# Extra matmuls on the adjacency table between the stages of a GIN layer

## What was changed

It adds matmuls with the first 125 columns of the table as the stationary and its first 512 columns as the moving operand. They write to bank 7, which nothing reads, and wait for nothing of their own. Per layer there are 58: 4 behind each half of the node product and 4 more before the wait for the parts, 14 ahead of the first narrow product, one behind each of its pieces and 12 behind the last, one behind each piece of the second, and 6 at the end.

```diff
         @block.tensor
         def _(eng):
+            def keep_clock(times):
+                for _ in range(times):
+                    eng.matmul(ps[0:P, 7, 0:512], adj[:, 0, 0:P], adj[:, 0, 0:512], start=True, stop=True)
+
             eng.wait_ge(s_merge, 1)
...
                     ins.then_inc(s_y, 1)
+                    keep_clock(4)
+                keep_clock(4)
                 eng.wait_ge(s_parts, l * 2 + 2)
...
+                keep_clock(14)
                 for j, c0, cw in PIECES:
                     eng.wait_ge(s_h[0], l * NP + j + 1)
                     eng.nop(nofuse=True)
                     eng.matmul(ps[0:GH, j, 0:cw], w2l, h[:, c0:c0 + cw], start=True, stop=True).then_inc(s_z[1], 1)
+                    keep_clock(1)
+                keep_clock(12)
                 for j, c0, cw in PIECES:
                     eng.wait_ge(s_h[1], l * NP + j + 1)
                     eng.matmul(ps[:, j, 0:cw], w3l, h[:, c0:c0 + cw], start=True, stop=True).then_inc(s_x, 1)
+                    keep_clock(1)
+                keep_clock(6)
```

## The program it belongs to

```python
def _bn(x, g, b):
    m = jnp.mean(x, axis=0)
    v = jnp.var(x, axis=0)
    return g * (x - m) * jax.lax.rsqrt(v + BN_EPS) + b
for l in range(L):
    S = jax.ops.segment_sum(X[src], dst, num_segments=N_NODES)
    Z = (1.0 + eps[l]) * X + S
    h = jax.nn.relu(_bn(Z @ W1[l].T + b1[l], g1[l], bt1[l]))
    h = jax.nn.relu(_bn(h @ W2[l].T + b2[l], g2[l], bt2[l]))
    X = h @ W3[l].T + b3[l]
```

## Baseline

| what | value |
|---|---|
| median of three runs | 3327.85 us (3322.54 to 3328.25) |
| time of the profiled execution | 3326.77 us |
| its span | 3325.0 us |
| TensorE busy in the span | 2503.7 us, 75% |
| mean granted TensorE clock | 0.71 of full |
| clock granted from 540 to 560 us (narrow products of one layer) | 0.50 |
| clock granted from 580 to 600 us (aggregation) | 1.00 |

### Its profile

One profiled execution on the slowest core, in us unless ns is written; L12 is line 12 of the kernel. 1 busy time (PEld: TensorE's weight loads), 2 busy tenths in 40 slices (PEclk: granted clock), 3 DMA queues, 4 the chain that ended last, 5 costly groups with the idle time before them and its releaser, 6 DMA issues. The chain is left out here.

```text
span 3325.0 us, 49218 instructions
## 1 busy us (share of the span) xinstructions
PE 2503.7 (75%) x9732; PEld 1555.0 (47%) x9733; DVE 1720.4 (52%) x5128; ACT 861.0 (26%) x2011; POOL 1355.1 (41%) x1326
## 2 busy tenths in 40 slices
PE   3677688885666666667799798889875877877787
PEld 1233444445566655664454344445433444444444
DVE  7999422223455454553426625643663555555555
ACT  1333133330111111110111211031122444544453
POOL 2100000002555555552377187347714555555550
PEclk9999777786555555555899899989985555555556
DMA  0000000003333323332111011011122111111110
GB/s 8 3 0 0 21 0 0 0 0 96 83 86 84 84 81 83 85 86 63 28 17 17 6 15 17 9 12 17 17 70 68 46 45 45 46 46 46 45 46 29
DMA packets 198946, 129.02 MB, mean 39 GB/s; under 512 B 137259, under 2 KB 182107, under 8 KB 197746
## 3 DMA queue, kind: packets, MB, share of 16 engines
q0 software_dynamic: 40224, 60.17, 8.2%
q1 hardware_dynamic: 152745, 59.97, 7.2%
q10 hardware_dynamic: 5803, 7.08, 0.8%
HBM read 107.59 MB, written 13.34 MB: 36 GB/s over the span
## 5 line engine op out<-in xcount | busy, mean ns | idle before, releaser
L1532 PE MATMUL ps<-adj,small 125*128 (+1 forms) x3150 | 633.0, 357 | 0.0
L1257 POOL DMA_INDIRECT edge_rows<-pay,small x425 | 513.7, 1209 | 129.2 <-issue 129.2
L1706 POOL DMA_INDIRECT adj<-h_rows,adj x416 | 397.2, 955 | 341.4 <-DVE adj L1771 208.2
L924 POOL DMA_INDIRECT work<-p_rows,small x416 | 396.1, 952 | 343.8 <-DVE work L1002 199.7
L1532 PEld LDWEIGHTS ps<-adj,small 125*128 125x128 bf16 x3150 | 311.9, 99 | 276.3 <-issue 14.6
L1081 PE MATMUL ps<-work 128*128 x1024 | 303.4, 451 | 113.3 <-DVE work L983 76.8
L1877 PE MATMUL ps<-adj 128*128 128x125 f32 x928 | 279.3, 454 | 144.6 <-DVE work L1781 125.4
L1092 PE MATMUL ps<-small,work 128*128 128x64 f32 x1024 | 252.8, 402 | 151.3 <-issue 151.0
L1877 PEld LDWEIGHTS ps<-adj 128*128 128x128 f32 x928 | 214.9, 322 | 298.2 <-issue 275.5
L1092 PEld LDWEIGHTS ps<-small,work 128*128 128x128 f32 x1024 | 242.8, 327 | 169.9 <-issue 169.3
L1081 PEld LDWEIGHTS ps<-work 128*128 128x128 f32 x1024 | 239.3, 323 | 130.8 <-issue 126.2
(11 more groups left out here) (309 smaller groups left out, 3230.1 us busy)
## 6 DMA issues: line engine op xcount, KB each, us to landing
work<-dst_all SPq DMA_DIRECT2D x256, 64.0 KB
work<-edge_attr SPq DMA_DIRECT2D x256, 64.0 KB
edge_rows<-pay,small POOLq DMA_INDIRECT x425
work<-p_rows,small POOLq DMA_INDIRECT x416
adj<-h_rows,adj POOLq DMA_INDIRECT x416
adj<-adj SPq DMA_DIRECT2D x232, 24.0 KB
pay<-edge_pay SPq DMA_DIRECT2D x106, 46.9 KB
work<-x_kept SPq DMA_DIRECT2D x2, 1562.5 KB, 6.4
```

Of the source, the lines that this page charges most:

```text
L924: eng.indirect_dma_start(gathered[:, at:at + D], None, p_rows[:, :], bass.IndirectOffsetOnAxis(ap=src_i[:, c:c + 1], axis=0)).then_inc(s_g ...
L1257: eng.indirect_dma_start(edge_rows[:, :], bass.IndirectOffsetOnAxis(ap=place[:, k:k + 1], axis=0), pay[:, k * ROW:(k + 1) * ROW], None).th ...
L1532: ins = eng.matmul(ps[:, j, 0:cw], parts[k][:, i * D:(i + 1) * D], cols, start=first and i == 0, stop=last and i == 2, skip_group_check=True)
L1706: eng.indirect_dma_start(gathered[:, at:at + D], None, h_rows[:, :], bass.IndirectOffsetOnAxis(ap=row3_i[:, c, DST_C:DST_C + 1], axis=0)). ...
```

## Forecast, written ahead of the run

The GIN phase was taken as a chain through one engine after another, TensorE at half clock; 12.7 us saved in each of layers 2 to 4 plus about 5 in layer 1, some 43, less about 6, gave 3291 us (3274 to 3318).

## On the chip

Run time went up by 0.66%.

The changed kernel takes 3348.58 us (median of ten runs, 3343.95 to 3364.34), against 3328.33 us before: a ratio of 1.0066, 95% interval 1.0047 to 1.0084. The forecast was 3291 us and a gain.

The account below looks back on a forecast made before the run.

Parts of the forecast that it names:

- the price of a filler between two products: GIN phase, narrow products: one added matmul behind each takes about 0.21 us at full clock, so seven products last about 6.8 us.
- a busy engine keeps its clock: GIN phase: fillers in the gaps before the narrow products should keep TensorE's clock up where it now falls.
- the second block fits its gap: Gap before the second narrow products: thirteen added matmuls of about 0.21 us each fit and lie off the path.
- way to slower: GIN phase: clock stays at half, fillers take 0.43 us, gaps overflow; 11.8 us a layer, about 3375 us; slower given 0.10.
- The 14 fillers ahead of the first products: Gap of 3.92 us before the first narrow products: fourteen fillers take 3.0 us, fit, and should keep the clock up.
- The aggregation: Aggregation in each of layers 2 to 4: starts at full instead of half clock, saving 1.8 us a layer.
- The later node products: Node product, layers 2 to 4: 10.70 to 5.4 plus 0.85 us of fillers, saving 4.4 us; may lose the clock in some layers.
- the layer read was not typical: First narrow products, layers 2 to 4: end 3.8 us sooner, of which about 2.5 us a layer is kept.

## Looking back

### Why the prediction was wrong

**The main cause.** The kernel became slower because of the one filler (added matmul) behind each narrow product. With these 56 matmuls (14 in each of four layers: 7 behind the first products, by W2, and 7 behind the second, by W3) left out and all blocks of fillers in the gaps kept, the kernel took 0.9948 of the time before, and with them alone, without blocks, 1.0118; the whole change took 1.0066. In the traces the GIN phase goes from 356.4 us to 379.7 with the whole change, 341.9 without the singles, and 399.1 with the singles alone.

**Missed: the price of a filler between two products.** I put it at 0.21 us, its columns at full clock, so that a product and its filler would take 0.97 us. It measured 1.23 us in the first products and 1.31 us in the second at full clock, and 2.25 and 2.42 us at the half, where the product alone takes 0.76 and 1.51 us. A filler cut to 8 columns still left 1.02 us in the first products at full clock, and 1.83 and 1.99 us in the first and second at the half. So at the half clock 0.32 to 0.48 us of the 0.74 to 0.91 us is the interruption, in which the stationary operand goes from the product's weights to the table and back, and the rest is columns. The weight loads of the changed kernel (start, duration, [idle before]) at the second products, still at full clock (L714 the product, L666 the filler):

```profile
461.56 0.29 PEld L714 LDWEIGHTS ps<-work,small 32*128 32x128 f32 x2 [0.63 <-ACT work L653]
462.51 0.13 PEld L666 LDWEIGHTS ps<-adj 125*125 125x125 f16 x1 [0.66 <-issue]
462.87 0.29 PEld L714 LDWEIGHTS ps<-work,small 32*128 32x128 f32 x2 [0.23 <-ACT work L653]
```

and those of the changed kernel with both products padded by zero weights from 32 to 97 rows (L718 the product, L670 the filler):

```profile
540.15 0.41 PEld L718 LDWEIGHTS ps<-work,small 97*128 97x128 f32 x2 [0.24 <-issue]
540.75 0.13 PEld L670 LDWEIGHTS ps<-adj 125*125 125x125 f16 x1 [0.19 <-issue]
541.12 0.41 PEld L718 LDWEIGHTS ps<-work,small 97*128 97x128 f32 x2 [0.24 <-ACT work L657]
```

In the first, the table's weights are loaded only at the end of the product, 0.95 us after its own first load (462.51 us; the product is recorded from 461.56 to 462.58). In the second they are loaded 0.60 us after it (540.75 us), under a product that runs from 540.36 to 541.28, and the filler costs 0.22 us (0.98 us per piece). The Trainium skill, "TensorE: Matmul & The Clock Gate", section "Part 2: What happens when you issue a matmul", says that weight loads are pulled ahead of running matmuls when the row groups don't conflict or when they go to the background weight buffer. The trace agrees for the products of 97 rows to 128 outputs; for those of 32 rows it shows no such overlap, and for 97 rows to 32 outputs none either (1.23 us per piece). Which property of the operands decides it was not tried, nor was a filler that keeps the product's own weights: that the change of weights is what the interruption costs is read from these rows.

**Missed: a busy engine keeps its clock.** I had the clock at full through both product stages once the gaps were filled. The gaps were filled, TensorE was busy for 3.00 of 3.00 us in windows of layer 1, and the granted clock still went from 1.00 to 0.62 and 0.50; in every layer and in both kinds of products it fell in the third to fifth. What decided was the rows that the products use: the same kernel with both products padded by zero weights from 32 to 97 rows kept 1.00 through both stages, and took 0.9928. The trace before had shown it already: 10.59 us of first products (from 620.33 us) and 10.78 us of second ones (from 634.53 us), each without a gap, all at 0.50:

```profile
620.00:640.00 20.00, 16.06 (x22) 4.79 (x23) 5.75 (x13) 14.20 (x24) 0.00 (x0) 0.50 0.00 0
```

I read that as a clock lost in the gap; it was also a clock that 32-row products could not win back, for with 97 rows and no filler it came back inside the first products, and the kernel took 0.9907. In layer 2 the kernel before even kept 1.00 through the gap of 3.92 us and fell to 0.52 only in the second microsecond of the first products (533 to 534 us). The Trainium skill, the same page, section "What's actually happening", has the clock gate set "based on how busy the PE has been recently". The trace agrees where TensorE idled: with 97 rows and no filler the clock went from 1.00 to 0.50 around a gap of 3.92 us. But where the clock fell in the changed kernel, TensorE was busy in 3.00 of 3.00 us as the profile counts it, and there the measurement decides.

The two misses multiply: slower pieces mean that fewer of them pass before the clock falls. Of the seven first products of layer 1, three passed at full clock with the singles, and about five without them (6.43 us for seven).

**Missed: the second block fits its gap.** I let thirteen fillers take 2.8 us in a gap of 3.6 us. The clock had fallen ahead of them, so they took 5.68 us and held the next product back by about 2 us in layer 1 (4.55 to 5.81 us in the other layers). My way to slower had this overflow (1.9 us); I gave it a tenth.

**Right.** The 14 fillers ahead of the first products took 3.24 us, fitted their gap and handed the products a full clock. The aggregation gained 3.9 us over four layers. The later node products ran partly at full clock, as I had allowed for. But the four fillers ahead of their second half, put at 0.85 us, measured 1.2 to 1.7 us, and the eight behind ran 3.65 us in a gap of 1.97: the stage lost 1.2 us in sum where I had 11 to 12 us of gain.

**Missed: the layer read was not typical.** I took 10.59 us for the first products of layers 2 to 4 from layer 3. In layers 2 and 4 their stage was already 1.1 and 1.0 us shorter than in layer 3 before the change (13.09 and 13.18 against 14.20 us), since they began at full clock, so there was less to gain.

**The slower end.** The path that I called the strongest way to slower, with 11.8 us more a layer, describes part of what happened in mechanism: the half clock in the pieces and the overflow. It came to 23.2 us and not 47: the aggregation and the first pieces of each stage ran at full clock, against a filler price between pieces that was higher still than the 0.43 us I had there.

### What to carry to other kernels

A filler in a gap is safely off the path only if it also fits there at the half clock (13 took 5.68 us in a gap of 3.6). A filler between two pieces of a stage that TensorE itself bounds is on the path at either clock, and its price can be more than its columns: 0.22 to 0.55 us at full clock here, by the product around it, for columns worth 0.21. It must be measured. Before adding activity to hold a clock, look whether the stage's own matmuls run without a gap at the half clock: then more busy time is not what they lack. Here, padding the contraction with zero rows, at no extra columns, gave 0.9907 with no filler at all, while the fillers gave 1.0066.

### What the runs showed of the hardware

The number of rows that a matmul uses did not change its duration at full clock: a product of 450 columns to 32 outputs is recorded with 0.91 to 0.94 us over 32, 97 and 128 rows. (To 128 outputs, between fillers, it is 1.02 us over 32 rows and 0.92 us over 97, where the filler's weights are loaded under the product.) It does change the clock granted: with the same fillers and the same columns, 32 rows ended at 0.50 and 97 rows stayed at 1.00.

A matmul of 8 columns between two others, on another stationary operand, added 0.26 us per piece to products of 32 rows and 32 outputs at full clock, more than the 0.21 us by which I had priced 512 columns.
